# First attention of a graph network kernel: the value product with V as weights, in units of two heads and half the queries

## The edit

A unit is now two heads and two of the four query blocks. V is the weight (64 columns for each head, the two heads going to the upper and lower 64 output partitions), and 256 columns of transposed probabilities move. The output stands with features on the partitions, which is what WO wants, so the OT transposes go. Its scale now varies along the columns: for each unit TensorE transposes the 128x4 inverse sums, ScalarE copies them out, TensorE spreads them over the partitions by two matmuls with a constant 4x128 matrix (`pick`), ScalarE copies that out and VectorE multiplies. The AD transposes and both degree counts move behind the attention. The split of the copies changes, too.

```diff
 UNIT_HEADS = [0, 2, 1, 3, 4, 6, 5, 7]
+TURNED_BY = ["DADA", "DDAD"]
+
+
+def rows_of(u):
+    return [(u // 2 * 2 + j % 2, u % 2 * 2 + j // 2) for j in range(NB)]
...
+            def take_turned(u, j):
+                if u >= 2:
+                    act.wait_ge(pair_out, u - 1)
+                evac(("PT", u, j), probsT[u % 2][:, j % 2, :, j // 2 * P:(j // 2 + 1) * P],
+                     src=lambda t: t[:, :].rearrange("p (k n) -> p k n", k=NB))
+
+            def take_inverse(u):
+                act.wait_ge(inverse_turned, u + 1)
+                act.activation(inverse_rows[:, u % 2, :], bank_of(("IB", u))[0:NB, UN:UN + P],
+                               ACT.Copy).then_inc(inverse_taken, 1)
+
+            def widen_inverse(u):
+                if u >= 2:
+                    act.wait_ge(attended_ready, u - 1)
+                evac(("IB", u), inverse_wide[:, u % 2, :], src=lambda t: t[:, 0:UN])
...
+            for u in range(NU):
+                for j in range(NB):
+                    if u + 1 < NU:
+                        exp0(u + 1, j)
+                    if j == 0 and u >= 2:
+                        widen_inverse(u - 2)
+                    if TURNED_BY[u % 2][j] == "A":
+                        take_turned(u, j)
+                if u:
+                    take_inverse(u - 1)
+            widen_inverse(NU - 2)
+            take_inverse(NU - 1)
+            widen_inverse(NU - 1)
...
+                for k in range(0 if b else NB):
+                    evac(("AD", k), A_DS[:, k, :])
...
+            def invert_sums(u):
+                own = slice(u * NB, (u + 1) * NB)
+                dve.wait_ge(exp_done, (u + 1) * NB)
+                dve.reciprocal(inverse_sums[:, own], row_sums[:, own]).then_inc(inverse_done, 1)
+
+            def take_attended(u):
+                n = slice(u % 2 * UN, (u % 2 + 1) * UN)
+                dve.wait_ge(pair_out, u + 1)
+                wait_emptied(dve, ("IB", u))
+                dve.tensor_tensor(attended[:, u // 2, n], outputs_of(u), inverse_wide[:, u % 2, :],
+                                  ALU.mult).then_inc(attended_ready, 1)
...
+            for u in range(NU):
+                for j in range(NB):
+                    if u + 1 < NU:
+                        row_least(u + 1, j)
+                    if j == 1 and u >= 2:
+                        take_attended(u - 2)
+                    if TURNED_BY[u % 2][j] == "D":
+                        take_turned(u, j)
+                invert_sums(u)
+            for u in range(NU - 2, NU):
+                take_attended(u)
...
-            for h in range(H + 1):
-                if h < H:
-                    for b in range(NB):
-                        pe.wait_ge(exp_done, h * NB + b + 1)
-                        turn(("PT", h, b), lambda k: cols(probs, h * NB + b, k))
...
+            for u in range(NU + 1):
+                for j in range(NB if u < NU else 0):
+                    h, b = rows_of(u)[j]
+                    pe.wait_ge(exp_done, u * NB + j + 1)
+                    turn(("PT", u, j), lambda k: cols(probs, h * NB + b, k))
+                if u == 0:
                     continue
...
+                v = u - 1
+                pe.wait_ge(inverse_done, v + 1)
+                wide = claim(("IB", v))
+                nc.tensor.transpose(wide[0:NB, UN:UN + P], inverse_sums[:, v * NB:(v + 1) * NB],
+                                    ident[:, :]).then_inc(inverse_turned, 1)
...
+                for m in range(NB):
+                    for i in range(2):
+                        h = v // 2 * 2 + i
+                        last = nc.tensor.matmul(outputs_of(v)[i * HD:(i + 1) * HD, :], VB[:, m, h * HD:(h + 1) * HD],
+                                                probsT[v % 2][:, i, m, :], start=(m == 0), stop=(m == NB - 1),
+                                                skip_group_check=True)
+                last.then_inc(pair_out, 1)
+                pe.wait_ge(inverse_taken, v + 1)
+                for b in range(2):
+                    last = nc.tensor.matmul(wide[:, b * P:(b + 1) * P], pick[:, b, :], inverse_rows[:, v % 2, :],
+                                            start=True, stop=True)
+                last.then_inc(ring_full, 1)
...
-            for b in range(NB):
-                pe.wait_ge(out_taken, b + 1)
-                turn(("OT", b), lambda k: cols(HH, b, k))
...
+                if b == 0:
+                    pe.wait_ge(count_built, 1)
+                    for m in range(NB):
+                        turn(("AD", m), lambda k: cols(A_SD, k, m))
```

More of the change, by code:

```diff
@@ L69, in ring_order @@
         add("BD", (b,), "AD"[b % 2])
-    for h in range(H):
-        for b in range(NB):
-            add("PT", (h, b), "AD"[b % 2])
-        if 2 <= h < 2 + NB:
-            add("AD", (h - 2,), "D")
-    for b in range(NB):
-        add("OT", (b,), "A")
+    for u in range(NU + 1):
+        for j in range(NB if u < NU else 0):
+            add("PT", (u, j), TURNED_BY[u % 2][j])
+        if u:
+            add("IB", (u - 1,), "A")
     for b in range(NB):
@@ L88, in ring_order @@
             add("X1T", (b,), "A")
+        for k in range(0 if b else NB):
+            add("AD", (k,), "A")
         if b:
@@ L196, in gnn_program @@
         B_DS = WA[:, 1, :, :]
-        probsT = [XT, WA[:, 2, :, :]]
+        probsT = [w.rearrange("p k n -> p (k n)").rearrange("p (i k n) -> p i k n", i=2, n=UN)
+                  for w in (XT, WA[:, 2, :, :])]
+        attended = KB
         vec = sb("vec", [P, 9, D])
@@ L210, in gnn_program @@
         inverse_sums = sb("inverse_sums", [P, H * NB])
+        pick = sb("pick", [NB, 2, P])
         cnt_s = sb("cnt_s", [P, NB])
@@ L240, in gnn_program @@
         window_key = hf[:, 1858:1986]
+        inverse_rows = hf[0:NB, 1536:1536 + 2 * P].rearrange("p (s n) -> p s n", s=2)
+        inverse_wide = hf[:, 1024:1024 + 2 * UN].rearrange("p (s n) -> p s n", s=2)
         ident_16 = sb("ident_16", [P, P], BF16)
@@ L326, in gnn_program @@
         out_full = sem("out_full")
+        pair_out = sem("pair_out")
+        inverse_done = sem("inverse_done")
+        inverse_turned = sem("inverse_turned")
+        inverse_taken = sem("inverse_taken")
+        attended_ready = sem("attended_ready")
+        pick_ready = sem("pick_ready")
         head_done = sem("head_done")
@@ L363, in src_hot_at, with outputs_of @@
             return (early_ready, c + 1) if c < EARLY else (src_hot_ready, c + 1 - EARLY)
+        def outputs_of(u):
+            return bank[u % NB][:, u // NB * UN:(u // NB + 1) * UN]
         def blocks(w):
@@ L404, in _ @@
             load("w12b", W_SD[:, :, :], blocks(a["w12"][:, D:2 * D]))
-            wait_full(sp, ("PT", H - 1, NB - 1))
+            wait_full(sp, ("PT", NU - 1, NB - 1))
             sp.dma_start(wcn[:, 1, :, :], blocks(a["wn"])).then_inc(loads["wcn"], 16)
@@ L419, in _ @@
             load("w12a", WC[:, :, :], blocks(a["w12"][:, 0:D]))
-            sp.wait_ge(out_full, 2 * NB)
+            sp.wait_ge(out_full, NB)
             load("w3a", w3[:, 0, :, :], blocks(a["w3"][0:D, :]))
@@ L461, in _ @@
             pool.memset(eps[:, :], EPS).then_inc(consts, 1)
+            link(pool.memset(pick[:, :, :], 0.0))
+            pool.affine_select(out=pick[:, :, :], in_=pick[:, :, :], compare_op=ALU.not_equal, fill=1.0, base=0,
+                               pattern=[[-2, 2], [-1, 2], [0, HD]], channel_multiplier=1).then_inc(pick_ready, 1)
             def add_counts(g, q, base):
@@ L540, in _ @@
             pool.wait_ge(loads["be22"], 16)
-            pool.wait_ge(out_full, 2 * NB)
+            pool.wait_ge(out_full, NB)
             for b in range(NB):
@@ L662, in _ @@
                 evac(("BD", b), B_DS[:, b, :])
[L664 to L679, removed]
@@ L680, in _, with exp0 @@
-            for b in range(NB):
-                turned(("OT", b), XT, b)
+            def exp0(u, j):
+                h, b = rows_of(u)[j]
+                k, row_ = h * NB + b, u * NB + j
+                act.wait_ge(row_max, row_ + 1)
+                act.activation(probs[:, k, :], probs[:, k, :], ACT.Exp, bias=nmax[:, row_:row_ + 1], scale=-1.0,
+                               accum_out=row_sums[:, row_:row_ + 1]).then_inc(exp_done, 1)
+            def take_turned(u, j):
[3 more added lines that the diff above has]
+                     src=lambda t: t[:, :].rearrange("p (k n) -> p k n", k=NB))
@@ new lines, in take_inverse @@
+            def take_inverse(u):
[7 more added lines that the diff above has]
+            for j in range(NB):
+                exp0(0, j)
@@ L693, in _ @@
                     turned(("X1T", b), XT, b)
-                    if b < NB - 1:
-                        std()
+                for k in range(0 if b else NB):
+                    evac(("AD", k), A_DS[:, k, :])
+                if b < NB - 1:
+                    std()
             for _ in range(NB - 1):
@@ L724, in take_out @@
                 for i in range(2):
```

(83 more changed lines are left out.)

## What the kernel has to compute

```python
# 512 nodes, 8 heads of 64, float32; this is the attention of the first of four layers
scores = jnp.einsum('hnd,hmd->hnm', q, k) / np.sqrt(HEAD_DIM) + bias[None, :, :]
attn = jax.nn.softmax(scores, axis=-1)
out = jnp.einsum('hnm,hmd->hnd', attn, v)
out = out.transpose(1, 0, 2).reshape(n, EMBED_DIM)
attn_out = out @ Wo.T + bo
h = layer_norm(x + attn_out, g1, beta1)
# later layers use the edge matrix and its row and column counts:
gamma = sums / counts[:, None]                            # layer 2: sums over edges
neighbor_mean = neighbor_sum / neighbor_count[:, None]    # layer 4
```

## Where the time went without the edit

| what | us |
|---|---|
| median of 3 runs (lowest, highest) | 509.13 (508.53, 509.41) |
| span of the profiled execution | 507.6 |
| TensorE busy in the span | 461.6 (91%) |
| VectorE busy | 318.0 (63%) |
| ScalarE busy | 186.0 (37%) |
| the product of probabilities and V: first start, last start | 153.3, 193.9 |
| first start of the output projection on the chain of waits | 195.89 |

### One profiled run, no edit

One profiled execution on the slowest core, in us unless ns is written; L12 is line 12 of the kernel. 1 busy time (PEld: TensorE's weight loads), 2 busy tenths in 40 slices (PEclk: granted clock), 3 DMA queues, 4 the chain that ended last, 5 costly groups with the idle time before them and its releaser, 6 DMA issues.

```text
span 507.6 us, 6860 instructions
## 1 busy us (share of the span) xinstructions
PE 461.6 (91%) x2185; PEld 280.3 (55%) x2185; DVE 318.0 (63%) x652; ACT 186.0 (37%) x361; POOL 149.4 (29%) x157
## 2 busy tenths in 40 slices
PE   5999999997879999989999998878798899999995
PEld 2532376665659996434444456755543786444432
DVE  7789999899787784886225103688998400357115
ACT  4399566755367742111102022342422231012010
POOL 4099044333440052312004400645526200013000
PEclk9999999999779999998999999999999899999999
DMA  7800000000071017341400110000004000000002
GB/s 256 279 0 1 1 3 1 1 3 1 2 287 46 1 48 286 125 151 56 145 0 0 35 49 0 1 1 0 0 2 165 1 0 1 0 1 0 1 0 83
DMA packets 13601, 25.80 MB, mean 51 GB/s; under 512 B 896, under 2 KB 1280, under 8 KB 13568
## 3 DMA queue, kind: packets, MB, share of 16 engines
q1 hardware_dynamic: 13568, 25.38, 14.3%
HBM read 24.33 MB, written 1.05 MB: 50 GB/s over the span
## 4 chain that ended last, share of the span: by engine, by line
PE 65%; DVE 26%; ACT 4%; issue 3%; DVEq 1%; DMA 0%; POOL 0%; POOLq 0%; SPq 0%; ACTq 0%
PE ring L1221 30%; PE banks L1400 6%; PE ring L1227 4%; PE banks L1340 4%; DVE G L1166 4%; DVE G L1172 4%; DVE HH L893 3%; DVE G L1183 3%; PE banks L1512 3%; PE ring L1512 3%; PE ring L1259 2%; PE ring L1347 2%; PE ring L1496 2%; PE ring L1323 2%; PE ring L1310 2%
## 5 line engine op out<-in xcount | busy, mean ns | idle before, releaser
L1221 PE MATMUL ring<-G,WA 128*128 128x512 f32 x160 | 71.9, 605 | 3.1 <-ACT WA L573 2.5
L503 POOL TENSOR_TENSOR RB<-X,vec 128x512 f32<-128x512 f32 x16 | 21.1, 1324 | 149.9 <-DVE X L1063 111.8
L1221 PEld LDWEIGHTS ring<-G,WA 128*128 128x128 f32 x160 | 30.4, 194 | 39.5 <-issue 36.8
L467 POOL TENSOR_TENSOR A_SD<-A_SD,HH 128x128 f32 x64 | 32.7, 511 | 56.3 <-ACT HH L633 47.8
L1340 PE MATMUL banks<-RB,WB 128*128 128x128 f32 x256 | 45.5, 304 | 0.0
L1067 DVE TENSOR_TENSOR HH<-ring,RB 128x512 f32<-128x512 f32 x14 | 9.6, 685 | 54.8 <-PE ring L1221 54.8
L587 ACT ACTIVATE sd<-mv,eps 128x1 f32<-128x1 f32 x32 | 9.4, 294 | 86.9 <-DVE mv L1043 86.9
L1166 DVE TENSOR_REDUCE G<-ring 128x256 f32<-128x2048 f32 x8 | 18.3, 2292 | 30.1 <-PE ring L1496 29.9
L1340 PEld LDWEIGHTS banks<-RB,WB 128*128 128x128 f32 x256 | 37.0, 206 | 0.0
L573 ACT ACTIVATE WA<-ring 128x512 f32<-128x512 f32 x40 | 23.2, 590 | 35.7 <-PE ring L1227 35.7
L537 POOL TENSOR_TENSOR G<-G 128x1024 f32<-128x1024 f32 x7 | 16.5, 2352 | 54.0 <-ACT G L709 35.9
(11 more groups left out here) (197 smaller groups left out, 927.7 us busy)
## 6 DMA issues: line engine op xcount, KB each, us to landing
WA<-in_wqkv SPq DMA_DIRECT2D x2, 1024.0 KB, 8.5
WB<-in_wo SPq DMA_DIRECT2D x2, 1024.0 KB, 6.6
WC<-in_w SPq DMA_DIRECT2D x2, 1024.0 KB, 7.7
G<-in_w SPq DMA_DIRECT2D x1, 2048.0 KB, 10.8
G<-in_w SPq DMA_DIRECT2D x2, 1024.0 KB, 6.9
WA<-in_xT SPq DMA_DIRECT2D x4, 256.0 KB, 5.0
WA<-in_wqkv SPq DMA_DIRECT2D x4, 256.0 KB, 5.2
vec<-in_g SPq DMA_DIRECT2D x4, 256.0 KB, 7.9
```

The lines of the kernel that those rows point to most:

```text
L467: pool.tensor_tensor(win, win, cnt_g[:, q, :, :], ALU.add).then_inc(group_added, 1)
L1221: last = nc.tensor.matmul(t[:, :], lhs(k), rhs_(k), start=(k == 0), stop=(k == n_k - 1))
```

## Measured

Slower: a run takes 0.69% more time than it did.

| | before | changed |
|---|---|---|
| median, us | 507.7 | 510.28 |
| lowest to highest, us | 502.34 to 509.61 | 507.99 to 513.06 |
| executions timed | 20 | 20 |
| span of the profiled execution, us | 507.6 | 510.4 |

The ratio of changed to before is 1.0069, 95% interval 1.0045 to 1.0092: slower, against a forecast of 2 us faster. The time lies inside the stated range, and the direction was wrong. The forecast of 507.0 us was reckoned from the 509.13 us of three executions; the twenty have a median of 507.7. The profiled execution of the changed kernel is one of its longer ones, 512.18 us against a median of 510.28, so its profile may show somewhat more than the usual loss.

What follows compares the result with a forecast made beforehand. It took TensorE to bound the kernel where the change acts, with a ring of waits replacing that bound afterwards. Gains of 2.0 and 1.3 us less 1.2 for the clock gave 507.0 us, 80% range 502 to 511.5.

Steps and rivals of the forecast that it cites:

- The product halves: First attention, TensorE: the product of a unit, 3.52 us before, halves; 1.7 us counted.
- TensorE's own work for a unit is about 4.0 us: First attention: TensorE's own work for a unit, spreading included, falls to about 4.0 us; output transposes (1.76 us) drop out.
- A ring of waits takes the place of TensorE's bound, 6.05 us a round: First attention: spreading waits for ScalarE's copy behind a later unit's last exponential; about 6.05 us a unit, against 5.3 to 5.7.
- A tail of 6.6 us: End of the first attention, after five rounds of 6.05 us: 6.6 us, within 40.4 us in all.
- 1.2 us for the clock: TensorE idles some 2 us in each unit and its clock may fall there: 1.2 us charged on average.
- 1.3 us net gained by the moved edge transposes: Before 228.55 us: they fill part of 2.48 us idle, behind which eight matmuls took 5.40 us; 1.3 us net gained.
- The sum: Whole kernel: 2.0 us gained in the attention, plus 1.3 for edge transposes, less 1.2 for the clock, so 507.0 us.
- a difference of two terms of 40 us: First attention, from the first product: 40.4 us after the change against 42.4 before, 2 us gained.
- strongest way to the slower side: Idle stretches drop the clock in most units, transposes and spreading take twice as long: 512 us; slower overall got 0.28.

## Afterwards

### Why the prediction was wrong

The main cause of the measured time is a ring of waits that the change created. TensorE spreads the inverse sums of one unit ahead of the transposes of the next unit but one, in its own order. The spreading waits for a ScalarE copy that stands behind the last exponential of that later unit; the exponentials wait for VectorE's minima; and VectorE gets to the last of these only after its copies of the transposes of the unit between, which stand behind the previous spreading. Each round took 6.43 us against 5.3 to 5.7 us for a head before. Cutting that one dependence, with every instruction left in place and the softmax's division thereby left out of the result, brought the round to 5.15 us and the kernel from a median of 510.28 to 501.8 us. Moving ScalarE's copy behind the second of four exponentials, with the result whole, gave 502.42 us, and issuing the spreading two transposed blocks later gave 502.22 us, where the kernel before took 506.66 us in the same session (505.7 without its longest execution). So the change with that copy in a better place is worth 3 to 5 us (ratio to before 0.9899, interval 0.9814 to 0.9984), and the place of one small copy cost more than that: 7.9 us by the medians, and in the profiles 510.4 us against 499.7.

Point by point:

- "The product halves." Right. TensorE spends 1.88 us on a unit's product (from 193.64 us to the next spreading at 195.52) against 3.52 for a head; 1.7 was forecast. The Trainium skill, in TensorEngine Tiling (Array Packing), section Theoretical Speedup, gives up to twofold where the small dimension of a matmul is at most 64, as the 64 columns of a head are. The trace agrees: 3.52 to 1.88 us is a factor of 1.87.
- "TensorE's own work for a unit is about 4.0 us." Low. It is 4.6 us (6.49 between two spreadings less 1.89 idle). With 1.76 us of transposes and 1.7 of product, the forecast left about 0.5 us for the rest; the four small spreading instructions take 0.64 us, and the transpose of the inverse sums 0.2.
- "A ring of waits takes the place of TensorE's bound, 6.05 us a round." The ring was there, on the path that was named. Its size is the first step that failed: the five rounds from 157.19 to 189.31 us took 32.1 us instead of 30.3. The rounds are of two kinds. Where ScalarE's copy of a transposed block stands behind the last exponential, the terms of the forecast add up to 6.3 us, and the three rounds took 6.38 or 6.39. Where it stands between the last two exponentials, they add up to 5.8 us, and the two rounds took 6.48 and 6.49. There the path runs through both exponentials and the copy between them, 0.72, 0.48 and 0.70 us before the copy of the inverse sums at 169.75, where the forecast counted one exponential and 0.3 us. The step from the start of a spreading to VectorE's first copy took 1.40 us instead of 1.2. ScalarE in order of time in the changed kernel:

```profile
167.85 0.72 ACT L690 ACTIVATE G<-G,nmax 128x512 f32<-128x512 f32 x1 [0.73 <-DVE nmax L1028]
...
168.57 0.58 ACT L595 ACTIVATE WA<-ring 128x512 f32<-128x512 f32 x1
169.05 0.71 ACT L690 ACTIVATE G<-G,nmax 128x512 f32<-128x512 f32 x1
...
169.75 0.25 ACT L701 ACTIVATE HH<-ring 4x128 f32<-4x128 f32 x1
```

- "A tail of 6.6 us." This is the second step that failed. It was 9.6 us, from 189.31 to 198.87. The clock took 1.6 us of it: the last spreading and transposes before the products needed 4.2 instead of 2.6 us. Even without that it was 8.0 us, 1.4 more than forecast: 2.6 us for spreading and transposes, and the two last products with their spreadings, one behind the other, at 2.6 and 2.7 us (193.53 to 196.16 and on to 198.87).
- "1.2 us for the clock." The size was near, 1.6 us in the one profile. It came as one fall at the end and not in each unit: the granted clock was 1.00 from 160 to 185 us and 0.69 from 190 to 195.
- "1.3 us net gained by the moved edge transposes." Right in kind. From the start of the projection to the second transposes of the next layer's input it was 38.05 us before (195.89 to 233.94) and 37.16 after (198.87 to 236.03): 0.9 us gained.
- The sum. By the start of the projection 3.0 us were lost, clock included, where 2.0 gained less 1.2 for the clock was forecast. The miss of 3.8 us is, each term rounded, 1.9 in the ring, 1.4 in the tail without the clock, 0.4 in the clock and 0.2 ahead of the first spreading, which started at 157.19 us instead of 156.96. The forecast gain hung on a difference of two terms of 40 us and could not bear that. At the second transposes the changed kernel was 2.1 us behind, at the end of the profile 2.8; of the last 0.7 us, some 0.3 came up in the second attention, between 340 and 347 us, and what caused the 0.7 us stays open.

The prediction named as its strongest way to the slower side that the clock would fall in most units. The kernel came out slower mainly by the ring itself, with the clock down for one stretch only. With ScalarE's copy moved behind the second exponential the clock stayed at 1.00 from 160 to 200 us, and so it did with the one dependence cut, with the copy behind the third exponential, and with the spreading two transposed blocks later: in these profiles its fall went with the idle time that the ring makes.

The ring also rests on TensorE not passing its waiting matmul. In the profile of the changed kernel the transposes of the next unit never start ahead of a waiting spreading, although two of their four exponentials are done when TensorE falls idle. The Trainium skill, in TensorE: Matmul & The Clock Gate, section The mechanism, states that matmuls start and end in program order and that only weight loads are pulled ahead. The trace agrees: the transposes begin at 177.08 and 183.56 us, 0.64 us behind their spreadings at 176.44 and 182.93, with TensorE idle for 1.80 and 1.89 us ahead of them.

### What to carry to other kernels

When a change hands a small result from engine to engine and back, follow each wait around until it closes on itself, and put into the sum every instruction that stands ahead of the small one in each engine's order: a copy of 0.25 us cost 1.4 us a unit (6.43 against 5.00) because of where it stood. Place such a copy as soon as its input is there, or give its consumer a later place; either end opens the ring. Where a forecast is the difference of two large terms, a loop walked five times needs its two kinds of rounds reckoned apart.

### What the runs showed of the hardware

The clock of TensorE fell after idle stretches of at most 1.89 us each. It had stood at 1.00 for 25 us of the same pattern, with TensorE busy 3.1 to 4.6 of each 5 us, and then fell shortly before 190 us without a longer pause (0.97 from 185 to 190 us, 0.69 from 190 to 195). Short pauses repeated are no guarantee of the full clock. When exactly it fell is seen in one profile of the changed kernel only.

The small matmuls were not small in time. A spreading has 4 rows and 128 moving columns, and its four instructions start over 0.64 us, 0.16 us each, where sixteen transposing instructions with all 128 rows took 1.80 us, 0.11 each.
